# A one-token shift inside SBUF: three transfers in place of fp32 matmuls and a copy

## The edit

The shift matmuls and the copy are taken out. SyncE waits for `x1` and issues three transfers inside SBUF: partitions 0 to 111 go one down, partitions 112 to 126 go one down, both tiles at once, and partition 127 of tile 0 goes to partition 0 of tile 1. The statistics wait for all three (48 counts). The row of zeros is written once. The wait of the attention product for the copy out of PSUM bank 6 becomes a wait for `x1`. The order of the other work on each engine stays.

```diff
--- before.py
+++ after.py
@@ -48,6 +48,8 @@
 UNITS = 6
 XUNITS = 4
 
+SHIFT_PIECES = [(0, 112), (112, 15)]
+
 
 WEIGHT = {name: n + 1 for n, name in enumerate(
     ["xq", "xo", "wo0", "w20", "qkv0", "w10", "qkv1", "wo1", "w11", "w21"])}
@@ -77,9 +79,8 @@
     return np.stack([np.where(j < i, MASKED, 0.0), np.where(j > i, MASKED, 0.0)], 1).astype(np.float32)
 
 
-def identities():
-
-    return np.eye(P, 2 * P + 4, k=4, dtype=np.float32)
+def identity():
+    return np.eye(P, dtype=np.float32)
 
 
 def at(n, per, k):
@@ -123,8 +124,8 @@
 
 
         pb = ctx.enter_context(nc.psum_tensor("pb", [P, 8, 512], F32))
-        ones_at = sb("ones_at", [P, 2 * P + 4])
-        id_f, down_f, carry_f = ones_at[:, 4:4 + P], ones_at[:, 3:3 + P], ones_at[:, 3 + P:3 + 2 * P]
+        ones_at = sb("ones_at", [P, P])
+        id_f = ones_at[:]
         mask_t = sb("mask_t", [P, 2, P])
         half_neg = sb("half_neg", [P, 2 * HEADS])
         eps_t = sb("eps_t", [P, NT])
@@ -252,7 +253,7 @@
 
         cur_load, res_load, orig_load = sem("cur_load"), sem("res_load"), sem("orig_load")
         x2_store = [sem(f"x2_store{u}") for u in range(2)]
-        pe_down, dve_down = sem("pe_down"), sem("dve_down")
+        shift_load = sem("shift_load")
         pe_xt, act_xhi, dve_xlo = sem("pe_xt"), sem("act_xhi"), sem("dve_xlo")
         pe_qkv, act_sq, act_v = sem("pe_qkv"), sem("act_sq"), sem("act_v")
         dve_ss, dve_cl, dve_rope = sem("dve_ss"), sem("dve_cl"), sem("dve_rope")
@@ -464,6 +465,12 @@
             sp.wait_ge(x1_store, 16 * SEQS)
             sp.wait_ge(y_store, 16 * SEQS)
 
+            def shift_down(c):
+
+                for first, rows in SHIFT_PIECES:
+                    sp.dma_start(x1[first + 1:first + 1 + rows, :, 1], x1[first:first + rows, :, 2]).then_inc(shift_load, 16)
+                sp.dma_start(x1[0:1, 1, 1], x1[P - 1:P, 0, 2]).then_inc(shift_load, 16)
+
             def run_l(g, layer=None):
                 a, b, c, d, par = l_roles(g)
                 if has_next(a):
@@ -475,6 +482,7 @@
                     sp.wait_ge(zero_made, 2)
                 if c is not None:
                     sp.wait_ge(dve_x1, at(c, 1, 1))
+                    shift_down(c)
                     if b is not None:
                         sp.dma_start(x_res[:], one(y_dram, seq_of(b, layer))).then_inc(res_load, 16)
                     if layer_of(c, layer) == LAYERS - 1:
@@ -675,13 +683,6 @@
                                               wqkv_hi[:, c, cols], wqkv_lo[:, c, cols]) for c in range(KC)])
                 mm.then_inc(pe_qkv, 1)
 
-            def shift_down(c):
-
-                pe.wait_ge(dve_x1, at(c, 1, 1))
-                pe.matmul(pb[:, 6, 0:P], down_f, x1[:, 0, 2], start=True, stop=True)
-                pe.matmul(pb[:, 6, P:2 * P], down_f, x1[:, 1, 2], start=True, stop=False)
-                pe.matmul(pb[:, 6, P:2 * P], carry_f, x1[:, 0, 2], start=False, stop=True).then_inc(pe_down, 1)
-
             def turn_h(b, c):
 
                 pe.wait_ge(dve_h, at(c, 1, 1))
@@ -754,7 +755,7 @@
                 if j == 0:
                     pe.wait_ge(act_v, at(b, NT, NT))
                     if c is not None:
-                        pe.wait_ge(dve_down, at(c, 1, 1))
+                        pe.wait_ge(dve_x1, at(c, 1, 1))
                 for k in range(2 if j < 2 else 4):
                     for t in range(NT if j < 2 else 1):
                         for u in (2 * j, 2 * j + 1):
@@ -833,8 +834,6 @@
                     scores(a, b, 0)
                 if a is not None:
                     project(a, d, 0, 1)
-                if c is not None:
-                    shift_down(c)
                 if a is not None:
                     project(a, d, 0, 0)
                 if d is not None:
@@ -1302,12 +1301,8 @@
                 nc.vector.tensor_tensor(x1[:, :, 0:3:2], pb[:, 6].rearrange("p (t c n) -> p t c n", t=NT, c=KC),
                                         x_res[:].rearrange("p t (c n) -> p t c n", c=KC), ALU.add).then_inc(dve_x1, 1)
 
-            def copy_shifted(c):
-                dve.wait_ge(pe_down, at(c, 1, 1))
-                nc.vector.tensor_copy(x1[:, :, 1], pb[:, 6, 0:2 * P].rearrange("p (t n) -> p t n", t=NT)).then_inc(dve_down, 1)
-
             def stats_h(c):
-                dve.wait_ge(dve_down, at(c, 1, 1))
+                dve.wait_ge(shift_load, at(c, 48, 48))
                 for t in range(NT):
                     e = nc.vector.bn_stats(l_st[:, t], x1[:, t, 0:2].rearrange("p c n -> p (c n)"))
                 e.then_inc(dve_bst, 1)
@@ -1422,7 +1417,6 @@
                     maxes(b, 0)
                     maxes(b, 1)
                 if c is not None:
-                    copy_shifted(c)
                     stats_h(c)
                 if a is not None:
                     rotate(a, 0, layer)
@@ -1548,6 +1542,7 @@
 
 
 
+            nc.gpsimd.memset(x1[:, 0, 1], 0.0)
             nc.gpsimd.memset(hg_hi[:, FC - 1].bitcast(F32), 1.0).then_inc(zero_made, 1)
 
             def inverse_norms(a, t):
@@ -1651,7 +1646,7 @@
         "wo": np.asarray(L0_ffn_wo), "lng": by_channel(L0_ffn_ln_g), "lnb": by_channel(L0_ffn_ln_b),
         "w1": w1_p.reshape(LAYERS, D, W1C * P), "b1": b1_p,
         "w2": w2, "b2": np.asarray(L0_ffn_b2)[0],
-        "rope": rope_tables(), "mask": masks(), "ident": identities(),
+        "rope": rope_tables(), "mask": masks(), "ident": identity(),
     }
     nc = bacc.Bacc("TRN2", target_bir_lowering=False, num_devices=1)
     args = []
```

## What the kernel has to compute

```python
def shift_token(t):
    t1, t2 = jnp.split(t, 2, axis=-1)
    t2 = jnp.pad(t2, ((0, 0), (1, 0), (0, 0)))[:, :-1]
    return jnp.concatenate([t1, t2], axis=-1)

def _layer(x, ...):
    ...
    x = x + o @ wo
    h = shift_token(x)
    mu = h.mean(-1, keepdims=True)
    var = h.var(-1, keepdims=True)
    h = (h - mu) / jnp.sqrt(var + 1e-05) * lg + lb
    h = h @ w1 + b1
    a, g = jnp.split(h, 2, axis=-1)
    h = a * jax.nn.gelu(g, approximate=False)
    x = x + h @ w2 + b2
    return x
```

## The kernel as it stood

| | us |
|---|---|
| median of 3 timed runs (lowest, highest) | 1511.82 (1511.55, 1512.5) |
| the profiled execution: time, span | 1511.55, 1509.8 |
| TensorE busy (matmul) | 1434.7 (95%) |
| VectorE busy | 1119.9 (74%) |
| ScalarE busy | 935.5 (62%) |
| GpSimd busy | 745.4 (49%) |
| chain that ended last: TensorE, VectorE, ScalarE | 82%, 8%, 4% |
| start of the x1 addition in two neighbouring iterations | 1056.79, 1092.66 |
| issue of one 42-partition transfer inside SBUF, median | 0.80 and 0.75 |
| issue of the 256 KB load of x_res at 1057.50 | 0.33 |

### Its profile

The page is one execution under the profiler, slowest core; times in us unless marked ns, Lnnn a source line. Parts: engine busy times, 40 slices in busy tenths (PEclk is TensorE's granted clock), DMA queues, the critical chain, the costliest instruction groups (busy, mean ns, idle before and its releaser), DMA issues.

```text
span 1509.8 us, 33600 instructions
## 1 busy us (share of the span) xinstructions
PE 1434.7 (95%) x11808; PEld 1275.3 (84%) x11808; DVE 1119.9 (74%) x3086; ACT 935.5 (62%) x2670; POOL 745.4 (49%) x570
## 2 busy tenths in 40 slices
PE   4999999867999999999999999999999999999997
PEld 4888888746888998889998888898888888888886
DVE  3766666446788888778877778887878788888874
ACT  2766666525666666666666656766666666666662
POOL 1121121044566666666666555566555556555652
PEclk9999999889999999999999999999999999999999
DMA  6311111200000100000000010110111100010000
GB/s 195 104 59 47 45 54 49 85 29 15 17 31 24 32 24 24 23 23 23 23 23 24 18 69 24 32 32 32 31 39 40 30 30 30 30 30 31 27 29 26
DMA packets 40675, 58.75 MB, mean 39 GB/s; under 512 B 6498, under 2 KB 22280, under 8 KB 40584
## 3 DMA queue, kind: packets, MB, share of 16 engines
q1 hardware_dynamic: 40584, 57.56, 11.9%
HBM read 37.93 MB, written 16.78 MB: 36 GB/s over the span
## 4 chain that ended last, share of the span: by engine, by line
PE 82%; DVE 8%; ACT 4%; issue 3%; DMA 1%; SPq 1%; POOL 1%; POOLq 0%; DVEq 0%; ACTq 0%
PE pb L511 37%; PE pb L788 7%; PE pb L733 6%; PE pb L802 6%; PE pb L764 6%; PE pb L748 5%; PE pb L826 4%; PE pb L572 2%; PE pb L560 2%; PE pb L610 2%; PE pb L614 2%; DVE p_t L1369 1%; DVE p_t L1383 1%; DVE r_cos L1350 1%; PE pb L549 1%
## 5 line engine op out<-in xcount | busy, mean ns | idle before, releaser
L1555 POOL TENSOR_TENSOR n_inv<-n_cl,half_neg 128x16 f32<-128x16 f32 x64 | 211.0, 3297 | 181.7 <-DVE n_cl L1341 178.1
L1058 ACT ACTIVATE p_t<-p_t,s_nm 128x128 f32<-128x128 f32 (+1 forms) x512 | 226.7, 448 | 13.6 <-DVE s_nm L1369 12.9
L511 PE MATMUL pb<-h_hi,w_hi 128*128 128x256 f32 x704 | 207.2, 294 | 3.2 <-DVE h_lo L1332 2.8
L511 PE MATMUL pb<-h_lo,w_hi 128*128 128x256 f32 x704 | 198.5, 282 | 0.0
L511 PE MATMUL pb<-h_hi,w_lo 128*128 128x256 f32 x704 | 198.5, 282 | 0.0
L1560 POOL TENSOR_TENSOR r_cos<-r_cos,r_sin 128x1024 f32<-128x1024 f32 x64 | 154.5, 2415 | 88.8 <-DVE r_sin L1356 88.8
L1016 ACT ACTIVATE qk_sq<-pb 128x512 f32<-128x512 f32 x128 | 72.3, 591 | 183.2 <-PE pb L511 183.2
L1049 ACT ACTIVATE pt_t<-pb 128x512 f32<-128x512 f32 x192 | 114.5, 597 | 105.1 <-PE pb L748 104.2
L511 PE MATMUL pb<-wqkv_hi,xt_hi 128*128 128x512 f32 x384 | 166.8, 434 | 5.8 <-DVE r_sin L1356 4.9
L1369 DVE CUSTOM_DVE_ANT_0 p_t<-pb,mask_t 128x128 f32<-128x128 f32 (+1 forms) x512 | 151.9, 352 | 27.1 <-PE pb L733 25.9
L1586 POOL TENSOR_TENSOR hg_lo<-hg,hg_hi 128x256 fp32r<-128x256 f32 x192 | 139.3, 746 | 53.0 <-DVE hg_hi L1400 53.0
(11 more groups left out here) (137 smaller groups left out, 4071.3 us busy)
## 6 DMA issues: line engine op xcount, KB each, us to landing
y_state<-x SPq DMA_DIRECT2D x32, 256.0 KB, 2.0
x_cur<-y_state SPq DMA_DIRECT2D x32, 256.0 KB, 2.6
x_res<-y_state SPq DMA_DIRECT2D x32, 256.0 KB, 2.7
x_in<-x SPq DMA_DIRECT2D x16, 256.0 KB, 2.9
x_state<-x SPq DMA_DIRECT2D x16, 256.0 KB, 2.1
x_orig<-x_state SPq DMA_DIRECT2D x16, 256.0 KB, 2.9
out<-x SPq DMA_DIRECT2D x16, 256.0 KB, 2.2
raw_a<-wqkv SPq DMA_DIRECT2D x2, 1536.0 KB, 8.9
```

Source lines behind the costliest of these rows:

```text
L511: mm = pe.matmul(dst, s, m, start=(n == 0 and k == 0), stop=(n == len(pairs) - 1 and k == 2))
L1058: e = nc.scalar.activation(pu, pu, ACT.Exp, bias=s_nm[:, j, k:k + 1], scale=-1.0, accum_out=s_sum[:, j, k:k + 1])
L1555: nc.gpsimd.tensor_tensor(n_inv[:, t], n_cl[:, t], half_neg[:], ALU.pow).then_inc(pool_inv, 1)
```

## Timing with the edit

The edit hardly moved the run time (-0.36%).

The changed kernel takes 1508.35 us (median of 10 runs, 1503.48 to 1509.9). The kernel before, run beside it, took 1512.51 us. The ratio is 0.9964 with a 95% interval of 0.9954 to 0.9975. By the ratio it is faster by 5.4 us (3.8 to 7.0), of the 18 us forecast; the two medians themselves lie 4.2 us apart. It lies just above the forecast range (1488 to 1507 us). In what follows, "us under" or "over the kernel before" is worked out from the ratio of the runs made beside each other. Item n is the n-th of the 32 that pass through the pipeline, counted from 0.

What follows compares the result with a forecast made beforehand. TensorE was taken to set the pace: 0.66 us of shift matmuls gone per iteration, about 0.1 us lost to late transfers, so 32 x 0.56 = 18 us saved from about 1512 us, giving 1494 us, between 1488 and 1507 us.

Steps and rivals of the forecast that it cites:

- the shift matmuls bound the kernel: On TensorE, three shift matmuls of 0.22 us stand in the chain each iteration; removing 0.66 us 32 times is worth 21.1 us.
- the transfers' latency is hidden in a steady iteration: On VectorE before the rotation, which had waited 0.90 us for squares: data arriving up to about 1060.8 is hidden.
- The 0.1 us put down for a loss: Per iteration, data arriving after about 1060.8 delays VectorE and the matmuls waiting for it; about 0.1 us expected lost.
- 32 times one steady iteration: Over the whole pipeline, the net gain of one steady iteration counted for every iteration: 32 x 0.56 = 18 us saved.
- The strongest way to end slower: SBUF-to-SBUF transfers issue or land slowly, data 2 us later, VectorE late by 1.4 us: about 1535 us; slower 0.07.

## Afterwards

### Why the prediction was right in kind and wrong in size

The prediction took the gain of one iteration and its small loss, and multiplied both by 32. The gain is there; the loss is not the same in every item.

**That the shift matmuls bound the kernel: right.** The prediction took 0.66 us in each of 32 iterations for their worth, 21.1 us. With the shift left out altogether, neither matmuls nor transfers, the kernel ran 21.6 us under the kernel before (ratio 0.9857, interval 18 to 25 us), and the first 31 items together took 20.6 us less. That the total comes so near to 21.1 us is in part luck: in the profiled execution the last item lost 4.1 us to a lower clock, and the four timed runs spread over 5 us (1490.45 to 1495.57).

**That the transfers' latency is hidden in a steady iteration: right.** It was said that the data would come 2.9 to 4.4 us after `x1` (whose end was read 0.06 us too early, at 1057.42 instead of 1057.48) and that an arrival up to about 3.4 us after it is hidden, because the rotation, the next work of VectorE, waited 0.90 us for its squares anyway. In the steady iterations the statistics started 3.4 to 3.5 us after `x1` (in one of the 22, item 16, other work of VectorE holds them back to 5.7 us with and without transfers). Most of these iterations took 35.3 us, as long as with no shift at all, against 35.9 us before. The 0.1 us put down for a loss was 0.04 us (22 items saved 13.6 us, 0.62 us each, of the 0.66 us).

**The step that failed: 32 times one steady iteration.** The loss of 0.1 us for each item was worked out on one iteration of the second layer (item 19) and multiplied by 32, as if the transfers had the same cover in every item. Only 22 of the 32 items behave so (item n is the n-th of the 32 that pass through the pipeline, counted from 0, and its piece of the span runs from its `x1` addition to the next). The main cause of the small result is that the other ten lost 10.7 us instead of saving 6.6 us, because there the transfer is late or there is no other work on TensorE that covers it, and in part because TensorE's clock fell. These sizes are those of one profiled execution of each kernel. By the timed runs the whole shortfall is 16.2 us (21.6 less the 5.4 measured). With five of the ten (items 0, 14, 17, 30 and 31) put back on matmul and copy, the kernel ran 13.3 us under the kernel before. With the transfers kept and the matmuls also run, it took 10 us more than before, with the steady iterations at their old length.

What made those items late or long:

1. *Held back in SyncE's queue at the layer boundary* (items 14 and 17, 5.6 us against the forecast). SyncE issues in its own order. Ahead of item 14's shift stood a wait for the split of the projection weights and a 1408 KB load; ahead of item 17's stood the wait for the split of `w2`. The statistics came 11.8 and 6.4 us after `x1`, against 9.4 and 3.4 us before. With both put behind the shift, the two items took 3.8 us less: this part is shown by a run. On each DMA engine descriptors are consumed in ring order, says the Trainium skill (DMA: Bandwidth & Descriptors, "Queues, rings and completion order"). The trace agrees: behind the 1408 KB load the shift's last transfer landed 5.8 us after its issue, else 1.7 us.

2. *The drain of the pipeline* (items 30 and 31, 6.6 us). In item 31 nothing else fills TensorE, so the transfers stand in the chain. Behind `x1` of the last item the changed kernel's chain reads (start, duration, what):

```profile
1475.97 0.69 SPq L471
...
1476.69 0.88 SPq L471
...
1477.62 0.59 SPq L472
...
1478.26 0.58 SPq L491
...
1478.88 0.80 SPq L458
...
1479.73 2.08 DMA hg_hi<-hg_lo
...
1481.95 0.73 PE pb L789 x2
1482.68 0.87 PE pb L693 x4
...
1485.96 8.71 PE pb L519 x60
```

   and the same stretch of the kernel before:

```profile
1483.20 0.49 PE pb L681 x2
...
1484.13 3.83 PE pb L788 x32
1487.96 0.45 PE pb L692 x4
...
1491.24 7.44 PE pb L511 x60
```

   The older transfers of the gated hidden layer (`hg_hi`) now queue behind the shift, and the second feed-forward product waits for them. From `x1` to the turn of `h` it takes 6.73 us (1475.95 to 1482.68) against 4.81 us (1483.15 to 1487.96): 1.9 us. The older transfers are only what ends last, though. The norm of `h` itself came as much later, since its statistics waited for the shift: it was done 6.4 us after `x1` (1481.56 + 0.73 = 1482.29, against 1475.93) where it had been done 4.5 us after it (1487.62 against 1483.14):

```profile
1481.56 0.73 DVE L1315 TENSOR_SCALAR h_n<-x,l_mv,l_rs 128x256 f32<-128x256 f32 x2 [1.10 <-POOL l_rs L1517]
```

```profile
1486.88 0.74 DVE L1320 TENSOR_SCALAR h_n<-x,l_mv,l_rs 128x256 f32<-128x256 f32 x2 [1.10 <-POOL l_rs L1523]
```

   So an order with the older transfers ahead would have gained at most about 0.4 us here (1482.29 to 1482.68), an estimate from these rows. The hidden layer's 60 matmuls then took 8.71 us against 7.44 us, 1.3 us, at a mean granted clock of 0.83 in this piece against 0.95. Together that is nearly all of the piece's 3.3 us. Of item 30's 2.0 us, 1.4 us go with the clock, and 0.6 us are left for the transfers net of the matmuls' gain: with the loads of the layer boundary moved, the same item kept its clock (1.00 against 0.89) and took 30.46 us instead of 31.86 us, its statistics as late as ever.

3. *Late landings in straight-line code* (items 1, 5, 18, 20 and 29, and part of item 0; about 5 us against the forecast). The statistics came 4.0 to 4.8 us after `x1` in the five. In each of them, and in each such item of the other kernels with transfers, the trace shows a packet of the instruction queue in the 4 us after `x1`, and the second or third transfer took 2.2 to 3.7 us to land. Items with no such packet, and with nothing that held SyncE's queue, landed in 2.1 and about 1.7 us. Which items are hit changes from kernel to kernel (1, 4, 13 and 28 with five items by matmul). The packet's time matters. Over the four kernels with transfers, a 16 KB instruction packet started 1.3 to 3.2 us after `x1`, while the transfers were under way, in 19 items, and in all of them the second or third transfer took 2.6 us or more. In ten items such a packet started no later than 0.3 us or no earlier than 3.4 us after `x1`, with the issue on time and no second instruction packet near, and both transfers landed as usual. Nothing was run that moves the packet alone, so this cause is seen beside the delay and not shown by an experiment.

4. *The clock.* TensorE's granted clock fell from 2.4 to 1.2 GHz for some microseconds in more places: in the pieces of items 0, 17, 30 and 31 it averaged 0.95, 0.96, 0.89 and 0.83; before it averaged 1.00, 1.00, 1.00 and 0.95. In the first three a wait for the shift transfers came ahead of it (item 17: 3.40 us of idle VectorE), or TensorE had stood partly idle as the pipeline drained. But in the last two items the drop does not need the transfers. It was there with the shift left out (0.94 and 0.80). With the last two items put back on matmul and copy it was there in the last one (0.86), where the same 140 matmuls were busy 20.45 us instead of 17.72 us. The Trainium skill (TensorE: Matmul & The Clock Gate, "What's actually happening") says that the gate is set by how busy the engine has been recently; the traces agree in that no drop stands in a steady, full iteration. Executions of one kernel differ in this too: seven of the kernel before took 1511.6 to 1515.4 us, the fastest at a mean granted clock of 0.984 and the slowest two at 0.981. Over the timed runs the clock averaged 0.979 in ten executions of the changed kernel and 0.982 in seven of the kernel before. As an estimate from these figures, this is worth up to 5 us (0.0035 x 1510 us, if TensorE was needed all that time), part of the 16.2 us. How much of it the transfers bring about, and why the last item lost less of its clock in the profiled run before (0.95) than in all the others, stays open.

The strongest way to end slower was named as transfers that are 2 us late in every iteration. Such delays do occur, but in single items, and there a delay of 2 us cost 1 to 2 us (37.66 us against 35.63 us in one item).

### What to carry to other kernels

When a piece of work on the bounding engine is replaced by a transfer, its price is paid where the pipeline is not full: read the first, the last and the boundary iterations as well as the steady one, and count the steady gain only for the iterations that are steady. Look down the queue that will issue the transfer for waits and big loads ahead of it, and for older transfers that will now stand behind it. Here 22 steady items saved 13.6 us and ten others gave back 10.7 us; keeping the old way in five of them was worth another 8 us.

### What the runs showed of the hardware

- Transfers inside SBUF of 112, 15 and 1 partitions took 1.62 us (two issues) and 0.59 us to issue and landed 2.3, 2.1 and 1.7 us after their issues; a 256 KB load from DRAM was issued in 0.33 us in the kernel before. The data was in place 3.4 us after it was ready to be moved, and only the last 1.7 us of that ran from the start of the third issue.
- A 0.5 KB transfer that usually lands in 1.7 us took up to 3.7 us with a packet of an instruction queue near it, and 5.8 us behind a 1408 KB load. In 19 of 19 items a 16 KB packet that started while the transfers were under way stood beside a late landing; in ten of ten that started before or after, both landed on time.
- Identical code at the end of the kernel differed by 2.75 us between two kernels, by the granted clock alone as far as the rows show (17.72 against 20.45 us busy for 140 matmuls, at 0.95 and 0.86).
